# Transformer block on one core: four dense PSUM banks, an earlier load of x, a reordered step and softmax operations over whole tiles

**Trace summary.** One profiled execution on the slowest core, in us unless ns is written; L12 is line 12 of the kernel. 1 busy time (PEld: TensorE's weight loads), 2 busy tenths in 40 slices (PEclk: granted clock), 3 DMA queues, 4 the chain that ended last, 5 costly groups with the idle time before them and its releaser, 6 DMA issues.

```text
span 755.3 us, 20582 instructions
## 1 busy us (share of the span) xinstructions
PE 684.5 (91%) x8518; PEld 626.7 (83%) x8518; DVE 525.7 (70%) x1127; ACT 349.5 (46%) x601; POOL 299.7 (40%) x381
## 2 busy tenths in 40 slices
PE   6879898998989899898998989899898998989897
PEld 5769796988979798797978979798797988979787
DVE  5554967768587776957767587776958767696643
ACT  3554724536263362725436263362625436263443
POOL 1022524345342534524354352534524354352422
PEclk9989999999999999999999999999999999999999
DMA  8521001020100202001020100202001020100101
GB/s 276 160 71 48 11 16 56 0 69 0 42 28 0 69 0 69 0 18 51 0 69 0 42 28 0 69 0 69 0 26 43 0 69 0 50 19 0 57 2 43
DMA packets 30145, 29.69 MB, mean 39 GB/s; under 512 B 4784, under 2 KB 28272, under 8 KB 30128
## 3 DMA queue, kind: packets, MB, share of 16 engines
q1 hardware_dynamic: 30128, 29.44, 12.7%
HBM read 25.11 MB, written 4.33 MB: 39 GB/s over the span
## 4 chain that ended last, share of the span: by engine, by line
DVE 33%; PE 25%; POOL 14%; ACT 11%; issue 8%; DMA 6%; SPq 4%; DVEq 0%; POOLq 0%; ACTq 0%
PE dense L310 20%; DVE probs_t L863 9%; DMA x_ln<-in_x_dram 5%; POOL g_lo L1122 5%; DVE probs L781 5%; DVE row_max L776 4%; ACT gelu L621 3%; PE att L310 3%; DVE h_lo L835 3%; DVE h L818 3%; POOL y_buf L1114 3%; ACT L621 3%; POOL y_buf L1112 2%; DVE row_sum L787 2%; SPq L230 2%
## 5 line engine op out<-in xcount | busy, mean ns | idle before, releaser
L863 DVE STREAM_TRANSPOSE probs_t<-probs 32x256 f32<-32x256 f32 x448 | 195.4, 436 | 7.3
L310 PE MATMUL dense<-h_hi,wqkv_hi 128*128 128x256 f32 x512 | 149.7, 292 | 13.0 <-ACT gelu L621 7.9
L310 PE MATMUL dense<-h_lo,wqkv_hi 128*128 128x256 f32 x512 | 145.8, 285 | 0.0
L310 PE MATMUL dense<-h_hi,wqkv_lo 128*128 128x256 f32 x512 | 145.6, 284 | 0.0
L589 ACT ACTIVATE qk<-dense 128x512 f32<-128x512 f32 x128 | 74.6, 595 | 133.8 <-PE dense L310 133.8
L310 PEld LDWEIGHTS dense<-h_hi,wqkv_hi 128*128 128x128 f32 x512 | 99.0, 193 | 18.0 <-ACT gelu L621 10.7
L1098 POOL TENSOR_TENSOR probs<-probs,row_inv 128x512 f32<-128x512 f32 x64 | 66.5, 1051 | 90.8 <-DVE row_inv L789 90.8
L1112 POOL TENSOR_TENSOR y_buf<-y_buf,gate 128x256 f32<-128x256 f32 x31 | 22.7, 733 | 193.8 <-DVE y_buf L876 193.8
L310 PEld LDWEIGHTS dense<-h_lo,wqkv_hi 128*128 128x128 f32 x512 | 99.2, 194 | 0.0
L310 PEld LDWEIGHTS dense<-h_hi,wqkv_lo 128*128 128x128 f32 x512 | 99.1, 194 | 0.0
L871 DVE TENSOR_TENSOR att_lo<-att,att_hi 128x512 fp32r<-128x512 f32 x64 | 41.4, 686 | 75.4 <-ACT att_hi L589 75.4
(11 more groups left out here) (99 smaller groups left out, 1630.7 us busy)
## 6 DMA issues: line engine op xcount, KB each, us to landing
gate<-gate_rows SPq DMA_DIRECT2D x64, 128.0 KB, 3.1
x_ln<-in_x_dram SPq DMA_DIRECT2D x16, 256.0 KB, 2.8
x_res<-in_x_dram SPq DMA_DIRECT2D x16, 256.0 KB, 2.7
out_dram<-y_buf SPq DMA_DIRECT2D x15, 256.0 KB, 2.2
gelu<-in_L_cond_W_dram SPq DMA_DIRECT2D x5, 256.0 KB, 2.6
qk<-in_L_cond_W_mod_dram SPq DMA_DIRECT2D x2, 512.0 KB, 6.2
v<-in_L_cond_W_qkv_dram SPq DMA_DIRECT2D x1, 1024.0 KB, 7.9
probs<-in_L_cond_W_qkv_dram SPq DMA_DIRECT2D x1, 1024.0 KB, 8.6
```

The costliest lines, as they stand in the source:

```text
L310: return nc.tensor.matmul(ps, a, b, start=start, stop=stop)
L863: last = nc.vector.transpose(dst, src[part * BLOCK:(part + 1) * BLOCK, :, c:c + BLOCK])
```

**Starting point.**

| | before |
|---|---|
| time, median of 3 | 758.4 us (758.1 to 758.56) |
| the profiled execution: time, span | 757.21 us, 755.3 us |
| TensorE matmul busy | 684.5 us (91%) |
| VectorE busy | 525.7 us (70%) |
| ScalarE busy | 349.5 us (46%) |
| GpSimd busy | 299.7 us (40%) |
| mean granted TensorE clock | 0.995 of full speed |

**Reference program.**

```python
def _attention(x, W_qkv, W_out, b_out):
    qkv = x @ W_qkv
    q, k, v = jnp.split(qkv, 3, axis=-1)
    ...
    attn = jnp.einsum('bqhd,bkhd->bhqk', q, k) * scale
    attn = jax.nn.softmax(attn, axis=-1)
    out = jnp.einsum('bhqk,bkhd->bqhd', attn, v).reshape(Bq, Tq, INNER)
    return out @ W_out + b_out

def _ff(x, W1, b1, W2, b2):
    return jax.nn.gelu(x @ W1 + b1, approximate=False) @ W2 + b2
...
mod = jax.nn.silu(c) @ W_mod + b_mod
sh_msa, sc_msa, g_msa, sh_mlp, sc_mlp, g_mlp = jnp.split(mod, 6, axis=-1)
x = x + g_msa * _attention(_modulate(_layernorm(x), sh_msa, sc_msa), W_qkv, W_out, b_out)
x = x + g_mlp * _ff(_modulate(_layernorm(x), sh_mlp, sc_mlp), W1, b1, W2, b2)
```

**Change tried.** There are four dense banks, given out in turn in the order of the units of a step. The two banks of scores are one tensor, and row maximum, subtraction, exponential, row sum and normalisation each take a tile's 1024 columns in one instruction, where before each took 512. The transposes of probabilities by TensorE in the first and last step write into the banks of the scores. x is loaded two steps ahead into the same buffer, in the queue ahead of the store of the output. In the looped step scores of tile 1 come before the values v2, and the projections qk0 and qk1 between ff1_1 and ff1_2; scale2 and shift2 come before scale1 and shift1; the low parts of gelu 2 and 3 go from GpSimd to VectorE, ahead of the transposes of tile 1. The first and last step have the same changes of form. Cut to its core:

```diff
-BANK = {"v0": 0, "v1": 1, "ln1t": 2, "ln2t": 0, "v2": 1, "v3": 2, "ff1_0": 0, "ff1_1": 1, "ff1_2": 2, "ff1_3": 0,
-        "qk0": 1, "qk1": 2, "qk2": 0, "qk3": 1, "qk4": 2, "qk5": 0, "ff2_0": 1, "ff2_1": 2, "o0": 0, "qk6": 1,
-        "o1": 2, "qk7": 1}
-
-END_BANK = {"ln2t": 1, "ff1_0": 2, "ff1_1": 0, "ff1_2": 1, "ff1_3": 2, "ff2_0": 0, "ff2_1": 1}
-
-LAST_BANK = {"o0": 1, "o1": 0, "ff2_0": 2, "ff2_1": 0}
+DENSE = 4
+UNITS = ["v0", "v1", "ln1t", "ln2t", "v2", "v3", "ff1_0", "ff1_1", "qk0", "qk1", "ff1_2", "ff1_3", "qk2", "qk3", "qk4",
+         "qk5", "ff2_0", "ff2_1", "o0", "qk6", "o1", "qk7"]
+BANK = {unit: i % DENSE for i, unit in enumerate(UNITS)}
+LAST_BANK = {"o0": 0, "o1": 1, "ff2_0": 2, "ff2_1": 3}
+END_BANK = {"ln2t": 0, "ff1_0": 1, "ff1_1": 2, "ff1_2": 3, "ff1_3": 0, "ff2_0": 1, "ff2_1": 2}
...
-        dense = [ctx.enter_context(nc.psum_tensor(f"dense{i}", [P, 2, TOK], F32)) for i in range(3)]
-        s_ps = [ctx.enter_context(nc.psum_tensor(f"scores{i}", [P, HALF], F32)) for i in range(2)]
-        pt_ps = ctx.enter_context(nc.psum_tensor("probs_t_ps", [P, HALF], F32))
+        dense = [ctx.enter_context(nc.psum_tensor(f"dense{i}", [P, 2, TOK], F32)) for i in range(DENSE)]
+        s_both = ctx.enter_context(nc.psum_tensor("scores", [P, 2, HALF], F32))
+        s_ps = [s_both[:, i, :] for i in range(2)]
...
+            load_x(2, Turn(3, 2))
+
+            def step(s, more=True):
 
                 prev, this, nxt = turns(sp, s)
-                if has_next:
-                    load_x(s + 1 if isinstance(s, int) else sp.snap(s + 1), nxt)
                 load_res(s, this)
+                if more:
+                    load_x(sp.snap(s + 2), Turn(None, nxt.made))
 
                 finish(s - 1 if isinstance(s, int) else sp.snap(s - 1), prev)
                 load_gate(gate2, 1, s, gate2_in)
 
-            with sp.Fori(1, STEPS - 1) as s:
+            with sp.Fori(1, STEPS - 2) as s:
                 step(s)
-            step(STEPS - 1, has_next=False)
+            step(STEPS - 2, more=False)
+            step(STEPS - 1, more=False)
...
-                for h in range(2):
-                    hold(pe, sub_made[2 * (1 - t) + h], this.before if t == 0 else this.made)
+                hold(pe, sub_made[1 - t], this.before if t == 0 else this.made)
...
-                if n == 0:
-                    hold(pe, pt_made[3], this.before)
-                else:
-                    pe.wait_ge(pt_made[n - 1], this.made)
-                pe.wait_ge(norm_made[n], this.made)
+                pe.wait_ge(sub_made[1], this.made)
+                if t == 1:
+                    pe.wait_ge(pt_made[half], this.made)
+                pe.wait_ge(norm_made[t], this.made)
                 for i in range(HP):
-                    last = nc.tensor.transpose(pt_ps[:, i * P:(i + 1) * P], probs[:, t, half, i * P:(i + 1) * P], ident[:, :])
+                    last = nc.tensor.transpose(s_ps[half][:, i * P:(i + 1) * P], probs[:, t, half, i * P:(i + 1) * P], ident[:, :])
...
                 values(1, this)
                 rows1_transposed(nxt)
                 rows2_transposed(prev)
+                scores(1, this)
                 values(2, this)
-                scores(1, this)
                 values(3, this)
-                for u in range(4):
-                    ff1(u, prev)
-                for u in range(6):
+                ff1(0, prev)
+                ff1(1, prev)
+                project_qk(0, nxt)
+                project_qk(1, nxt)
+                ff1(2, prev)
+                ff1(3, prev)
+                for u in range(2, 6):
                     project_qk(u, nxt)
                 attend(0, this)
                 ff2(0, prev)
...
-            def exp(t, half, this):
-                n = 2 * t + half
-                act.wait_ge(sub_made[n], this.made)
-                e = probs[:, t, half, :]
-                nc.scalar.activation(e, e, ACT.Exp, scale=DH ** -0.5).then_inc(exp_made[n], 1)
+            def exp(t, this):
+                act.wait_ge(sub_made[t], this.made)
+                e = probs[:, t, :, :]
+                nc.scalar.activation(e, e, ACT.Exp, scale=DH ** -0.5).then_inc(exp_made[t], 1)
...
+            def step(s):
+                prev, this, nxt = turns(act, s)
+                take_v(0, this)
+                take_v(1, this)
+                exp(0, this)
+                high_part(h2_hi, h2, h2_made, h2_hi_made, prev.made)
+                take_v(2, this)
+                take_v(3, this)
 
                 high_part(h1_hi, h1, h1_made, h1_hi_made, nxt.made)
+                exp(1, this)
+                gelus(0, prev)
+                gelu_high(0, prev)
+                gelus(1, prev)
+                gelu_high(1, prev)
                 take_qk(0, nxt)
                 take_qk(1, nxt)
+                gelus(2, prev)
+                gelu_high(2, prev)
+                gelus(3, prev)
+                gelu_high(3, prev)
+                for u in range(2, 6):
...
-                return ap.rearrange("p (g k) -> p g k", k=SEQ)
+                return ap.rearrange("p h (g k) -> p (h g) k", k=SEQ)
 
             def by_row(ap):
-                return ap.unsqueeze(2).to_broadcast([P, 2 * HP, SEQ])
-
-            def maxima(t, half, this):
+                return ap.unsqueeze(2).to_broadcast([P, 2 * PAIRS, SEQ])
+
+            def maxima(t, this):
                 dve.wait_ge(s_done[t], this.made)
-                nc.vector.tensor_reduce(row_max[:, t, half, :], heads(s_ps[half][:, :]), AX.X, ALU.max).then_inc(max_made[t], 1)
-
-            def subtract(t, half, this):
-                n = 2 * t + half
-                dve.wait_ge(max_made[t], this.halves[half])
-                nc.vector.tensor_tensor(heads(probs[:, t, half, :]), heads(s_ps[half][:, :]), by_row(row_max[:, t, half, :]),
-                                        ALU.subtract).then_inc(sub_made[n], 1)
-
-            def sums(t, half, this):
-                n = 2 * t + half
-                dve.wait_ge(exp_made[n], this.made)
-                nc.vector.tensor_reduce(row_sum[:, t, half, :], heads(probs[:, t, half, :]), AX.X, ALU.add).then_inc(sum_made[t], 1)
-                dve.wait_ge(sum_made[t], this.halves[half])
-                nc.vector.reciprocal(row_inv[:, t, half, :], row_sum[:, t, half, :]).then_inc(inv_made[t], 1)
+                nc.vector.tensor_reduce(row_max[:, t, :], heads(s_both[:, :, :]), AX.X, ALU.max).then_inc(max_made[t], 1)
+
+            def subtract(t, this):
+                dve.wait_ge(max_made[t], this.made)
+                nc.vector.tensor_tensor(heads(probs[:, t, :, :]), heads(s_both[:, :, :]), by_row(row_max[:, t, :]),
+                                        ALU.subtract).then_inc(sub_made[t], 1)
+
+            def sums(t, this):
+                dve.wait_ge(exp_made[t], this.made)
+                nc.vector.tensor_reduce(row_sum[:, t, :], heads(probs[:, t, :, :]), AX.X, ALU.add).then_inc(sum_made[t], 1)
+                dve.wait_ge(sum_made[t], this.made)
+                nc.vector.reciprocal(row_inv[:, t, :], row_sum[:, t, :]).then_inc(inv_made[t], 1)
...
 
             def step(s):
                 prev, this, nxt = turns(dve, s)
-                count_halves(dve, s, this)
                 stores, loads = dve.snap(s * 16), dve.snap(s * 16 + 32)
                 ln1_stats(nxt, loads)
                 ln2_stats(1, prev)
                 ln1_rows(nxt)
-                maxima(0, 0, this)
                 ln2_rows(1, prev)
-                subtract(0, 0, this)
-                maxima(0, 1, this)
-                subtract(0, 1, this)
+                maxima(0, this)
+                subtract(0, this)
+                scale2(dve.snap(s - 1), prev)
                 scale1(dve.snap(s + 1), nxt)
-                scale2(dve.snap(s - 1), prev)
-                sums(0, 0, this)
-                sums(0, 1, this)
-                maxima(1, 0, this)
-                subtract(1, 0, this)
+                sums(0, this)
                 h2_low(prev)
-                maxima(1, 1, this)
-                subtract(1, 1, this)
+                maxima(1, this)
+                subtract(1, this)
                 h1_low(nxt)
-                sums(1, 0, this)
-                sums(1, 1, this)
-                transpose_probs(0, range(0, 4), this)
+                transpose_probs(0, range(0, 1), this)
+                sums(1, this)
+                transpose_probs(0, range(1, 4), this)
+                gelu_low(2, prev)
+                gelu_low(3, prev)
                 transpose_probs(1, range(0, 1), this)
                 att_low(0, 0, this)
                 att_low(0, 1, this)
...
-            def normalise_probs(t, half, this):
-                pool.wait_ge(inv_made[t], this.halves[half])
-                e = probs[:, t, half, :].rearrange("p (g k) -> p g k", k=SEQ)
-                nc.gpsimd.tensor_tensor(e, e, row_inv[:, t, half, :].unsqueeze(2).to_broadcast([P, 2 * HP, SEQ]),
```

(168 more changed lines are left out.)

59 lines of the change are left out of this document (15 added, 44 removed).

**Estimate beforehand.** TensorE, 91% busy, sets the pace and only its waits can be won: a gain of 1.4 us plus 0.4 a step, 14 x 1.8 = 25 us, 758.4 - 25 = 733 us, range 722 to 748.

**After the run.** Run time went down by 7.6%.

The kernel after takes 700.53 us (700.04 to 701.36), beside 758.25 us for the kernel before on the same chip: a ratio of 0.924 (95% interval 0.9224 to 0.9256), 57.7 us less. The profiled execution took 700.35 us, with a span of 698.6 us and a mean granted clock of 0.994, so the clock is not the cause.

A forecast was written before the change was run, and what follows sets the result against it.

The forecast's parts named there:

- the new waits: In the looped step: scores of tile 1 would newly wait 1.1 us for VectorE's subtraction, and qk0 some 0.5 us for h1_lo.
- the holes: TensorE's waits in the looped step for h_lo, v, gelu and probs_t, some 3.2 us a step, all that can be won.
- largest term: Before ff1_0: TensorE's 1.3 us a step wait for h_lo goes, through x's early load; scale2 first brings h2 forward.
- hidden loss and the shorter VectorE chain: In the looped step: less exposed issue and a shorter VectorE chain add an estimated 0.4 us.
- The wait of scores of tile 1 for the whole subtraction of tile 0: VectorE ends that subtraction near 393.3 us, TensorE is ready at about 392.2: a new wait of 1.1 us.
- The wait of qk0 for h1_lo: The projection qk0 waits some 0.5 us, behind a whole subtraction and a 1.03 us subtraction of its own.
- The waits left over: TensorE's remaining waits in the looped step are about 1.9 us, a gain of 1.4 us.
- The wait for the transposes of tile 1: At attend(1): still only about 0.3 us, though two gelu_low (about 2.1 us) precede the transposes on VectorE.
- The order of the matrix units: Two projections between the first and second pair of ff1 hide gelu, whose wait was about 0.6 us a step.
- the wait for v: TensorE's wait for the copy of v, 1.0 us a step, removed by the fourth bank.
- The ends: Start and end of the kernel, outside the fourteen looped steps, were taken as even, with no gain or loss.

**Why the prediction was right in direction and wrong in size.**

The prediction was 733 us (722 to 748) and "faster"; the kernel took 700.5 us where the one before took 758.25, 57.7 us less instead of the 25 us forecast. The direction was right, and so was the view that TensorE is the engine whose holes count. The gain is made of holes of TensorE that went: each of the fourteen looped steps became 3.8 us shorter, 52.7 of the 57.7 us. The main cause is VectorE's order: the low part of h2, which TensorE needs for the MLP, no longer stands behind the softmax of tile 1 (put back behind it, 24.5 us return), and next the earlier load of x (18.7 us return without it). The prediction had 1.8 us a step. Of the 33 us that it lacks, about 15 lie in the new waits, which it made too large, about 13 in the holes, which it read too small, and 5 in the start, the end and the spread of the runs. And the mechanism of its largest term was another.

**The largest term had the wrong mechanism.** The prediction counted out TensorE's wait of 1.33 us for the low part of h2, before the first MLP product, and was right that it goes; but it gave the late load of x as the reason, helped by scale2 coming first. With x early alone in the kernel before, this wait stayed at 1.3 us and the kernel took 743.7 us. What held it was the length of VectorE's list: from the maximum of tile 0, which needs TensorE's scores, VectorE worked without a gap until the low part was done, and the maximum and subtraction of the first half of tile 1, 1.3 us, stood in front of it. The change puts the low part ahead of the softmax of tile 1. With that one call put behind the whole tile's maximum and subtraction, and all else as after, the kernel took 725.0 us: 24.5 us come back, the largest of the parts that were undone. This is not quite the old place, as it puts 2.3 us of work in front and not 1.3; in the kernel before the hole itself was 1.4 us a step, some 20 us over fourteen steps (an estimate from the starts of the matmuls around it). Two other parts of the same term are seen in the timelines and were not isolated. The low part needs the high part, and in a step of the kernel before this was there only 0.52 us ahead of the low part, so the place in the list alone could not have won more than that of its start. With scale2 and shift2 first, the high part of h2 begins 1.07 us after GpSimd's first shift begins, where before it began 2.08 us after: 1.0 us of room, and the prediction was right there. And the subtraction that makes the low part took 1.37 us before and 0.85 after. The first MLP product comes 8.1 us behind the scores of tile 0, where it came 10.7 us behind them on average before: 2.6 us earlier, where 2 was forecast.

**The holes were read from the wait totals and were larger.** "Only these can be won, some 3.2 us a step" was the frame; the step got 3.8 us shorter although 0.84 us of waits were left. The listed idle time of TensorE understates a hole: matmul records overlap (0.28 us each, issued every 0.12 us), so the start of a hole is hidden under the record before it, and the second product after a hole came 0.19 us behind the first in place of 0.12. With the low part late, the listed wait was 1.46 us, while from one product's start to the next were 1.84 us against a usual 0.24, a loss of 1.6 us. The largest hidden part lies elsewhere: the kernel before lost 1.7 us a step between the scores of tile 0 and v2, where 1.03 us are listed for the copy of v, measured against the kernel with TensorE's old order put back, in which nothing waits there. With x early alone 0.7 of the 1.7 were left. Over the step the listed waits (those for h_lo, v, gelu, probs_t and the normalised rows) fell from 3.4 to 0.8 us; 1.2 us of the 3.8 were hidden. The prediction allowed 0.4 us for hidden loss and the shorter VectorE chain together.

**The new waits were over-sized.** The wait of scores of tile 1 for the whole subtraction of tile 0 was put at 1.1 us and measured 0.55: TensorE was ready 3.6 us after the scores of tile 0 began, as forecast, but VectorE ended the subtraction 4.0 us after them and not 4.8. The early load made that room: with it put back, and the rest as after, the subtraction ended 5.2 us after them. The wait of qk0 for h1_lo was put at 0.5 us and did not occur: h1_lo was there 0.57 us before qk0 started. The waits left over were forecast at 1.9 us a step and measured 0.84. The wait for the transposes of tile 1, forecast unchanged at 0.3 us, was unchanged.

**The order of the matrix units was counted as a gain.** It was said that qk0 and qk1 between the MLP products hide gelu. With the old order put back, and the rest as after, the kernel took 694.6 us, 6.0 us less than the kernel after: four banks suffice for gelu, and the new place of the scores of tile 1 makes the 0.55 us wait. The fourth bank was meant for the wait for v; in the new order it pays at gelu and in the start and end instead: with three banks the kernel took 716.8 us, 16.2 us more, with a wait of 0.5 us for gelu in each step and none for v.

**The ends were taken as even.** The start up to the first scores of the loop became 4.4 us shorter and the last part 0.4 us longer. No run isolated the start's gain; with three banks that stretch was 1.2 us longer than after, so the bank may be a part of it.

The early load of x is the second term: with it put back the kernel took 719.3 us, 18.7 us more, and TensorE's wait at scores of tile 1 rose from 0.55 to 1.7 us. That the late load holds VectorE up was forecast rightly (VectorE stood idle 1.55 us for it in a step before); where it reaches TensorE was right only for v and the normalised rows, not for the low part of h2. The whole-tile softmax instructions are small: with two instructions of 512 columns each the kernel took 704.2 us, 3.6 us more. Undone one at a time, the five parts give 24.5 + 18.7 + 16.2 + 3.6 - 6.0 = 57.0 us, near the 57.7 measured. Some of that closeness is luck: the runs with the late load, with three banks and with the split softmax had medians raised by runs at a lower granted clock (0.986 to 0.992). Their runs at 0.995 or more give 17.0, 14.8 and 2.7 us, and the five parts then 53.0. Nor are the parts independent: the early load won 14.7 us alone in the kernel before, and 18.7 us hang on it in the kernel after. What scale2 and shift2 ahead of scale1 and shift1, and the gelu parts moved to VectorE, are worth was not tried. From the rows of the kernel after, without scale2 and shift2 first the high part of h2 would be there at 365.9 us in place of 364.9 and the low part at 366.7, past the 366.43 at which the first MLP product starts: an estimated 0.3 to 0.4 us a step.

**What to carry to other kernels.**

When an engine that runs its list in order makes a small operand that TensorE waits for, look at what stands ahead of it in that list: moving one call by two places was worth 24.5 us here, and the early load alone had left that wait at its 1.3 us. Size a hole from start to start of the matmuls around it, against a kernel without it: the listed waits showed 1.46 of 1.6 us lost in one place and 1.03 of 1.7 in another. Undo the parts of a bundled change one at a time: one of the five cost 6.0 us inside a change that won 57.7.

**What the runs showed of the hardware that was not expected.**

The same VectorE subtraction, h_lo from two SBUF operands of 128x512, takes 0.68 us on average in the kernel with the late low part, where, in the step looked at, it ran after GpSimd's work, and 1.37 us with x early alone, where GpSimd was normalising probabilities (389.36 to 391.40 us) as it started at 390.58 us. The groups of VectorE in the kernel with the late low part, 90 to 640 us:

```profile
L835 DVE TENSOR_TENSOR h_lo<-h,h_hi 128x512 fp32r<-128x512 f32 x26 | 16.7, 682 | 0.0
```

In the kernel after, GpSimd's normalisation of tile 0 came while the low part ran (0.85 us there), and took 2.35 us; with the low part late it took 1.91 us. GpSimd's timelines, first of the kernel after, then of the one with the late low part:

```profile
365.15 2.35 POOL L1079 TENSOR_TENSOR probs<-probs,row_inv 128x1024 f32<-128x1024 f32 x1
```

```profile
419.77 1.91 POOL L1079 TENSOR_TENSOR probs<-probs,row_inv 128x1024 f32<-128x1024 f32 x1
```

The Trainium skill, page "SBUF — State Buffer", section "SBUF: two separate sides", says that a VectorE operation with two SBUF inputs and a GpSimd operation that reads SBUF lock each other out of a shared port, and that the first to start holds it for its whole instruction. These rows agree: with x early alone the subtraction ended 0.55 us after GpSimd was done, and in the kernel after, where it started before the normalisation, it was GpSimd that took longer (2.35 us against 1.91); there it also met the end of GpSimd's shift, which ran to 365.20 us, and took 0.85 us itself. It was not isolated by a run of its own. If it is so, up to 0.7 us (1.37 less 0.68, an estimate) of the wait for h_lo before the change came from meeting GpSimd's normalisation, which ran from 396.73 to 398.77 us there with the low part at 397.96 us; the h_lo rows of the kernel before had a mean of 1030 ns, over the two kinds.

The whole-tile maximum and subtraction took 1.19 and 1.22 us on average (in the kernel with the late low part), and with two instructions of 512 columns each 2 x 0.68 and 2 x 0.69 us as recorded. By these records the joined pair saves 0.3 us, but the wait at scores of tile 1, which ends with that pair, moved by 0.14 us and the step by 0.14 us: the records overstate what joining saves.
